# Recurrent block on 8 cores: products of zeros first, x also laid out by feature, scaled by GpSimd, another order of first steps and a split last unit

## The diff under test

- TensorE begins with 28 products of zeros (128 x 128 by 128 x 512) that nothing reads, and adds 10 more, accumulated as zeros, ahead of the second prefix tile.
- The constants and the first prefix tile come in one transfer.
- From chunk 2 on, `xnT` is made without TensorE and ScalarE. The segment's x is also given with features on partitions (`xsegT`, laid out on the host). VectorE writes the chunk's scale and offset as two columns, which go to DRAM and come back as rows sent to all partitions. GpSimd multiplies by the one and adds the other.
- The ring has 12 steps per chunk instead of 13, so the waits of several products name other evictions. In the first chunk the transpose of K (`KT`) goes ahead of V, and the transposes of chunk 1's x go between the halves of Q.
- The loads of the chunks, the rows and the stores of s stand in a new order on SyncE's queue.
- The last unit of the feed-forward part is split into two of 256 columns, and in every unit the product by s is taken from the eviction's result while ScalarE computes tanh.

```diff
+UN = [(n, c, 512) for n in range(NC) for c in (0, 512)][:-1] + [(NC - 1, 512, 256), (NC - 1, 768, 256)]
+UG = [0, 8, 16, 24, 33]
...
-    xpre = nc.dram_tensor("xpre", [128, NPT * DM], F32, kind="ExternalInput")
-    cst = nc.dram_tensor("cst", [128, NCC], F32, kind="ExternalInput")
+    cxp = nc.dram_tensor("cxp", [128, NCC + NPT * DM], F32, kind="ExternalInput")
+    xpre = cxp[:, NCC:NCC + NPT * DM]
...
-    (U_K0, U_K1, U_G0, U_G1, U_V0, U_V1, U_Q0, U_AT, U_Q1, U_XT, U_KT, U_O0, U_O1) = range(13)
+    (U_K0, U_K1, U_G0, U_G1, U_V0, U_V1, U_Q0, U_AT, U_Q1, U_KT, U_O0, U_O1) = range(12)
 
     def slot(i, u):
-        return (13 * i + u) % 4
+        return (12 * i + u) % 4
...
-        for j in range(NSL):
+        e.dma_start(out=CHB[:, 0:2 * NCC + 2048].bitcast(F32), in_=cxp[:, 0:NCC + 1024]
+                    ).then_inc(l_xt1[0], 16)
+        for j in range(1, NSL):
...
-            if j == 0:
-                e.dma_start(out=cS[:, :], in_=cst[:, :]).then_inc(l_cst, 16)
...
-        e.wait_ge(a_xh, 2)
+        e.wait_ge(a_xh, 4)
...
+        xT_chunk(2)
         e.wait_ge(a_xn, 1)
         x_chunk(2)
-        for i in range(NC + 2):
-            if i + 3 < NC:
-                e.wait_ge(a_xn, i + 2)
-                x_chunk(i + 3)
...
+        e.wait_ge(a_xn, 2)
+        x_chunk(3)
+        for c in range(2, NC):
+
+            e.wait_ge(d_ln, 2 * c - 2)
+            if c >= 4:
+                e.wait_ge(l_rb[c % 2], 16 * (c // 2 - 1))
+            e.dma_start(out=rrow[c % 2, :].rearrange("(p k) -> p k", k=2),
+                        in_=rbc[:, 2 * c:2 * c + 2]).then_inc(l_rw, 16)
+            e.wait_ge(l_rw, 16 * (c - 1))
+            if c < 4:
+                e.wait_ge(p_xt, 2)
+            else:
+                e.wait_ge(g_xt, c - 3)
+            e.dma_start(out=rB[c % 2], in_=rrow[c % 2:c % 2 + 1, :].broadcast_to([128, 256])
+                        ).then_inc(l_rb[c % 2], 16)
+            if c + 2 < NC:
+                x_chunk(c + 2)
+            if c + 1 < NC:
+                if c >= 3:
+                    e.wait_ge(g_xt, c - 2)
+                xT_chunk(c + 1)
+            if c >= 4:
+                store(c - 4)
...
         e.wait_ge(g_ms, 3)
         for i in range(1, NC + 2):
             a, o = i - 1, i - 2
+            c = i + 1
+            if c < NC:
+                e.wait_ge(l_rb[c % 2], 16 * (c // 2))
+                e.wait_ge(l_xtt[c % 2], 16 * (c // 2))
+                x3 = xtt[c % 2].rearrange("p (d n) -> p d n", n=128)
+                r3 = rB[c % 2].rearrange("p (n k) -> p k n", k=2)
+                e.tensor_tensor(x3, x3, r3[:, 0:1, :].broadcast_to([128, NDM, 128]), ALU.mult
+                                ).then_inc(g_xm, 1)
+                e.wait_ge(g_xm, c - 1)
+                e.tensor_tensor(xnT3[:, :, 128 * c:128 * c + 128], x3,
+                                r3[:, 1:2, :].broadcast_to([128, NDM, 128]), ALU.add
+                                ).then_inc(g_xt, 1)
             if a < NC:
...
-            cs = slice(NPT + c, NPT + c + 1)
-            step(v.tensor_copy(scA[:, cs], nY[:, 8:9]))
-            v.scalar_tensor_tensor(biA[:, cs], mv[:, 16:17], -1.0, nY[:, 8:9],
+            v.tensor_copy(rbc[:, 2 * c:2 * c + 1], nY[:, 8:9]).then_inc(d_ln, 1)
+            v.scalar_tensor_tensor(rbc[:, 2 * c + 1:2 * c + 2], mv[:, 16:17], -1.0, nY[:, 8:9],
                                    ALU.mult, ALU.mult).then_inc(d_ln, 1)
...
-        for q in range(2 * NC):
-            c0 = 512 * (q % 2)
-            z, th = zF[q % 2], thF[q % 2]
+        for q, (n, c0, w) in enumerate(UN):
+            z, th, sq = zF[q % 2][:, 0:w], thF[q % 2][:, 0:w], sF[q % 2][:, 0:w]
             v.wait_ge(p_y, q + 1)
             if q >= 2:
                 v.wait_ge(l_out[q % 2], 16 * (q // 2))
-            v.tensor_tensor(z, bank[4 + q % 4], b2S[:, c0:c0 + 512], ALU.add).then_inc(d_z, 1)
+            v.tensor_tensor(z, bank[4 + q % 4][:, 0:w], b2S[:, c0:c0 + w], ALU.add).then_inc(d_z, 1)
+            v.wait_ge(d_z, q + 1)
+            v.wait_ge(l_s[q % 2], 16 * (q // 2 + 1))
+            v.scalar_tensor_tensor(sq, z, 0.5, sq, ALU.mult, ALU.mult).then_inc(d_w, 1)
+            v.wait_ge(d_w, q + 1)
             v.wait_ge(a_th, q + 1)
-            v.scalar_tensor_tensor(th, th, 1.0, z, ALU.add, ALU.mult).then_inc(d_u, 1)
+            v.scalar_tensor_tensor(th, th, 1.0, sq, ALU.add, ALU.mult).then_inc(d_u, 1)
             v.wait_ge(d_u, q + 1)
-            v.wait_ge(l_s[q % 2], 16 * (q // 2 + 1))
-            v.scalar_tensor_tensor(th, th, 0.5, sF[q % 2], ALU.mult, ALU.mult).then_inc(d_w, 1)
-            v.wait_ge(d_w, q + 1)
             v.wait_ge(l_x[q % 2], 16 * (q // 2 + 1))
-            v.tensor_tensor(z, th, xF[q % 2], ALU.add).then_inc(d_o, 1)
+            v.tensor_tensor(z, th, xF[q % 2][:, 0:w], ALU.add).then_inc(d_o, 1)
...
-                a.wait_ge(g_xs, NPT + 2)
-            else:
-                a.wait_ge(d_ln, c - 1)
-            if c >= 1:
+            a.wait_ge(g_xs, NPT + 2)
...
         xT(0)
         xnorm(1)
 
+        KT(0)
+        Q(0, 0)
         xT(1)
-        Q(0, 0)
         Q(0, 1)
-        KT(0)
         sbd(0)
         for i in range(1, NC):
             o = i - 2
-            if i + 1 < NC:
-                xnorm(i + 1)
             sig(i - 1)
             Q(i, 0)
             if o >= 0:
                 asT(o, slot(i, U_AT))
             Q(i, 1)
-            if i + 1 < NC:
-                xT(i + 1)
             KT(i)
             if o >= 0:
...
             return t.matmul(o, l, r, start=start, stop=stop, skip_group_check=True)
 
 
+
+        t.wait_ge(d_zz, 1)
+        for k in range(28):
+            mm(bank[0], zz[:, 0:128], zz[:, :], True, True)
         t.wait_ge(d_cb, 1)
         for j in range(NPT):
+            if j == 1:
+                for k in range(10):
+                    mm(bank[0], zz[:, 0:128], zz[:, :], False, False)
             t.wait_ge(a_xh, j + 1)
             s0, s1 = j == 0, j == NPT - 1
...
-            t.wait_ge(a_xt, c + 1)
+            if c < 2:
+                t.wait_ge(a_xt, c + 1)
+            else:
+                t.wait_ge(g_xt, c - 1)
             for ns in range(2):
 
                 if c == 0:
                     t.wait_ge(l_wk, 16)
-                elif ns == 1:
+                elif ns == 0:
+                    t.wait_ge(a_q, 2 * c)
+                elif c >= 2:
                     t.wait_ge(a_kt, 2 * c)
                 for dm in range(NDM):
                     i = mm(ring[slot(c, U_K0 + ns)][:, :], xnT_(dm, 128 * c, 128),
...
-            t.wait_ge(a_q, 2 * c + 1)
-            k = ringb[slot(c, U_KT)]
+            if c >= 1:
+                t.wait_ge(d_v, 2 * c + 2)
+            k = ringb[slot(c, U_KT if c else U_AT)]
...
                 i = mm(psc[:, 128 * hp:128 * hp + 128], Wk_(at, 128 * hp, 128),
                        TP[at][:, 128 * hp:128 * hp + 128], at == 0, at == NDM - 1)
         i.then_inc(p_s0, 1)
+        KT(0)
         V(0, 0)
         V(0, 1)
+        Q(0, 0)
         xT(1)
-        Q(0, 0)
         Q(0, 1)
-        KT(0)
...
 
             if i >= 3:
                 t.wait_ge(a_o, 2 * (i - 3) + 1)
-            elif i == 2:
-                t.wait_ge(d_g, 2)
+            else:
+                t.wait_ge(a_q, 2 * i - 1)
             G(a, 0)
             scores(a, 1)
             if i >= 3:
                 t.wait_ge(a_o, 2 * (i - 3) + 2)
-            else:
-                t.wait_ge(a_q, 2 * i)
+            elif i == 2:
+                t.wait_ge(d_g, 2)
...
             retained(a, 3)
-            if i + 1 < NC:
-                xT(i + 1)
             KT(i)
             su(a)
             if o >= 0:
 
+                t.wait_ge(a_q, 2 * i + 1)
                 O(o, 0, slot(i, U_O0))
-                t.wait_ge(a_q, 2 * i + 2)
                 O(o, 1, slot(i, U_O1))
 
```

More of the change, by code:

```diff
@@ L56, in build_nc @@
     out = nc.dram_tensor("out", [SEG, DM], F32, kind="ExternalOutput")
+    xsegT = nc.dram_tensor("xsegT", [128, NC * DM], F32, kind="ExternalInput")
+    rrow = nc.dram_tensor("rrow", [2, 256], F32, kind="Internal")
     s_scr = nc.dram_tensor("s_scr", [SEG, DM], F32, kind="Internal")
@@ L77, in build_nc @@
     AB = SB("AB", [128, 16384], BF16)
-    HB = SB("HB", [128, 16384], BF16)
+    CHB = SB("CHB", [128, 2 * NCC + 16384], BF16)
+    cS = CHB[:, 0:2 * NCC].bitcast(F32)
+    HB = CHB[:, 2 * NCC:2 * NCC + 16384]
     EB = SB("EB", [128, 5120], F32)
-    cS = SB("cS", [128, NCC], F32)
     cB = SB("cB", [128, NPT], BF16)
@@ L89, in build_nc @@
     vE = SB("vE", [128, 10], F32)
-    d_wm = SEM("warm_ready")
+    d_wm, d_zz = SEM("warm_ready"), SEM("zeros_ready")
     nY = SB("nY", [128, 10], F32)
     nT = SB("nT", [128, 10], F32)
+    rbc = SB("rbc", [128, 2 * NC], F32)
+    zz = SB("zz", [128, 512], BF16)
     warm = SB("warm", [128, 1], F32)
@@ L115, in w1_, with w2_ @@
         return W3[:, 1024 * (k - 8) + 128 * dm:1024 * (k - 8) + 128 * dm + 128]
-    def w2_(lt, c0):
+    def w2_(lt, c0, n):
```

(109 more changed lines are left out.)

## The program it belongs to

```python
# x: (2, 8192, 1024); 16 heads of 64; 0.99 is the decay
xn = layernorm(x)
Q, K, V = xn @ Wq + bq, xn @ Wk + bk, xn @ Wv + bv
scores = Q @ K.T / 8                        # per head, causal
r = (scores * 0.99 ** (i - j)) @ V          # i >= j
s = layernorm(r) * gamma + beta
s = (s * sigmoid(xn @ Wg + bg)) @ Wo + bo
f = gelu(xn @ w1 + b1) @ w2 + b2            # 1024 -> 4096 -> 1024
out = x + s * silu(f)
```

## The kernel as it stood

| what | before |
| --- | --- |
| median of 3 runs | 893.57 us (892.94 to 894.79) |
| profiled execution: its time, and its span on the slowest core | 894.01 us, 892.4 us |
| spans of the 8 cores | 888.6 to 892.4 us |
| granted clock of TensorE, all cores | 0.998 to 0.999 |
| busy: TensorE, VectorE, ScalarE, GpSimd | 870.7, 396.6, 318.8, 157.7 us |
| chain that ended last | TensorE 96%, VectorE 1%, ScalarE 1%, DMA 1%, issue 1% |
| TensorE busy, 140 to 345 us (chunk loop) | 205.0 of 205.0 us |
| GpSimd busy there | 73.4 us |
| period of a chunk, from the chain (174.61, 195.59, 216.57) | 20.98 us |
| TensorE's waits in the first chunks: L851 for VectorE L491; L781 for ScalarE L650; L781 for ScalarE L627 | 0.9, 1.1, 0.7 us |
| GpSimd pass over 128 x 1024 (L351) | 2352 ns |
| xseg chunk, 512 KB, issue to landing: whole span; 0 to 145 us | 5.3; 19.1 us |
| DMA share: 100 to 140 us; 140 to 345 us | 1.00; 0.52 |

### Its profile

One profiled execution on the slowest core, in us unless ns is written; L12 is line 12 of the kernel. 1 busy time (PEld: TensorE's weight loads), 2 busy tenths in 40 slices (PEclk: granted clock), 3 DMA queues, 4 the chain that ended last, 5 costly groups with the idle time before them and its releaser, 6 DMA issues.

```text
span 892.4 us, 16124 instructions; the slowest of 8 cores (888.6 to 892.4 us)
## 1 busy us (share of the span) xinstructions
PE 870.7 (98%) x5980; PEld 467.2 (52%) x5980; DVE 396.6 (44%) x739; ACT 318.8 (36%) x502; POOL 157.7 (18%) x157
## 2 busy tenths in 40 slices
PE   4999999999999999999999999999999999999997
PEld 2664566666666666666544444444444444444443
DVE  5834457777777777776610144001440014300243
ACT  4731045555544554444543211441114310133100
POOL 3651022333333333343310000000000000000000
PEclk9999999999999999999999999999999999999999
DMA  8999997555455544333589143101431013410133
GB/s 274 331 156 181 218 184 123 105 110 102 101 116 102 110 96 95 73 72 72 184 286 316 40 117 108 36 1 32 111 106 36 1 36 107 114 30 0 36 107 95
DMA packets 24988, 100.81 MB, mean 113 GB/s; under 512 B 2768, under 2 KB 2896, under 8 KB 20688
## 3 DMA queue, kind: packets, MB, share of 16 engines
q1 hardware_dynamic: 21600, 69.89, 25.3%
q0 software_dynamic: 3312, 29.89, 20.7%
HBM read 110.78 MB, written 31.46 MB: 159 GB/s over the span
## 4 chain that ended last, share of the span: by engine, by line
PE 96%; DMA 1%; DVE 1%; ACT 1%; issue 1%; POOL 0%; SPq 0%; DVEq 0%; ACTq 0%; POOLq 0%
PE ring L781 59%; PE psc L781 18%; PE pR L781 17%; DMA HB<-xpre 1%; PE ring L966 1%; PE ring L851 1%; PE ring L923 1%; ACT AB L636 0%; ACT W L697 0%; ACT AB L650 0%; ACT AB L649 0%; ACT xnT L627 0%; DVE EB L541 0%; PE pR L809 0%; DVE bnst L514 0%
## 5 line engine op out<-in xcount | busy, mean ns | idle before, releaser
L781 PE MATMUL ring<-xnT,W 128*128 128x128 bf16 (+1 forms) x1792 | 228.6, 288 | 0.0
L781 PEld LDWEIGHTS ring<-xnT,W 128*128 128x128 bf16 x1792 | 133.5, 98 | 90.9 <-issue 0.5
L689 ACT ACTIVATE HB<-ring,cS 128x512 bf16<-128x512 f32 x128 | 87.9, 687 | 128.1 <-PE ring L781 128.1
L603 DVE TENSOR_TENSOR EB<-psc,EB 128x512 f32<-128x512 f32 x16 | 11.1, 691 | 266.7 <-PE psc L781 266.7
L781 PE MATMUL ring<-W,xnT 128*128 128x512 bf16 x512 | 118.5, 379 | 1.9 <-ACT AB L650 1.1
L776 ACT ACTIVATE EB<-EB 128x512 f32<-128x512 f32 x32 | 20.1, 629 | 204.3 <-DVE EB L603 204.3
L781 PEld LDWEIGHTS ring<-W,xnT 128*128 128x128 bf16 x512 | 49.2, 98 | 58.6 <-issue 2.9
L636 ACT ACTIVATE AB<-ring,cS 128x128 bf16<-128x128 f32 x128 | 36.6, 368 | 78.4 <-PE ring L781 78.4
L781 PE MATMUL ring<-WGO,xnT 128*128 128x512 bf16 x256 | 60.5, 379 | 0.0
L351 POOL TENSOR_TENSOR AB<-AB,HB 128x1024 f32<-128x1024 f32 x16 | 37.6, 2352 | 121.5 <-ACT AB L667 121.5
L781 PE MATMUL ring<-WGO,EB 128*128 128x512 bf16 x256 | 57.9, 379 | 0.0
(11 more groups left out here) (152 smaller groups left out, 1053.7 us busy)
## 6 DMA issues: line engine op xcount, KB each, us to landing
HB<-xseg SPq DMA_DIRECT2D x16, 512.0 KB, 5.3
w2b<-w POOLq DMA_DIRECT2D x8, 1024.0 KB, 10.6
EB<-xseg SPq DMA_DIRECT2D x32, 256.0 KB, 3.7
EB<-s_scr SPq DMA_DIRECT2D x32, 256.0 KB, 4.0
out<-EB SPq DMA_DIRECT2D x32, 256.0 KB, 2.4
w1b<-w POOLq DMA_DIRECT2D x6, 1024.0 KB, 10.8
W<-w1b SPq DMA_DIRECT2D x1, 6144.0 KB, 24.1
xnT<-xpre SPq DMA_DIRECT2D x4, 1024.0 KB, 29.3
```

What stands on the lines that cost most here:

```text
L603: v.tensor_tensor(z, bank[4 + q % 4], b2S[:, c0:c0 + 512], ALU.add).then_inc(d_z, 1)
L689: a.activation(HB[:, 512 * lt:512 * lt + 512], ring[hslot(k)][:, :], AF.Gelu, bias=cS[:, C_B1 + lt:C_B1 + lt + 1]).then_inc(a_h, 1)
L781: return t.matmul(o, l, r, start=start, stop=stop, skip_group_check=True)
```

## Expected

TensorE, busy for 98% of the span, was taken to bound the kernel; savings of 6.3 (transposes), 2.5 (start), 2.0 (tail) and 1.4 (first chunks' gaps) sum to 12.2 us, giving 881.4 us, range 878.5 to 885.5.

## Timing with the edit

The kernel now needs 11.5% more time.

The changed kernel takes 998.37 us (median of 6 runs, 992.17 to 1008.62) against 893.64 us before on the same chip: a ratio of 1.115, 95% interval 1.113 to 1.117. Forecast were 881.4 us.

The account below looks back on a forecast made before the run.

Parts of the forecast that it names:

- the transposes taken off its queue: Chunk loop: transposes of normalised x go for 14 of 16 chunks, 0.45 us of TensorE each, 6.3 us saved in all.
- Full pace at the start: Second to fifth prefix tile: products of zeros bring TensorE to full pace, three tiles take 5.67 instead of 8.16 us, 2.5 saved.
- the tail: Last eviction to last addition: half-wide units, with the product by s during ScalarE's work, save 2.0 of 4.0 us.
- the first steps: One-off TensorE gaps in the first chunks (0.9, 1.1, 0.7 us): first and last go, middle stays; 1.4 us saved.
- The replacement runs off the path: Chunk loop: 21.4 us from scales to the K needing them; less 4.7 of GpSimd passes, 16.7 remain for two small transfers.
- GpSimd has room for 4.7 us more per period: Chunk loop: GpSimd is busy 73.4 of 205 us, 7.5 per period, so two added passes of 2.35 us fit.
- The strongest way to end slower: Two transfers behind weight loads take 19.1 us together; 14 chunks each 2.4 us late, 34 us in all; slower given 0.06.

## Looking back

### Why the prediction was wrong

The main cause: the scales' way by DRAM takes longer than the chunk loop has room for, and it also drops GpSimd's passes onto VectorE's short chain of scales. With only these transfers left out, all passes kept, the kernel took 894.1 us, the time of before (ratio 0.9995); with them it took 998.4.

- *TensorE bounds the kernel, and the transposes taken off its queue save 6.3 us.* The transposes are gone, but with the transfers left out the fastest core took 882 us, 3.6 less than the fastest with the transposes back (885.3); the slowest lost the gain to one collision of passes and chain.
- *Full pace at the start saves 2.5 us, the tail 2.0, the first steps 1.4.* With only the way of x undone the kernel took 890.3 us against 892.7: 2.4 of these 5.9 came. The tail gave 1.7 (4.0 to 2.3 us), and of the first chunks' three waits (2.7 us) one of 1.4 was left in the changed kernel, as forecast. The start gave next to nothing. Its 2.5 us were read on the one core where tiles two to five were slowest (8.16 us, 5.6 to 6.8 on the other seven), and the 2.54 us that the ten products of zeros take themselves were put at nothing. They now take 5.6 us at full pace on every core, but the fifth begins at 19.8 to 24.0 us, no sooner than before (19.4 to 23.2).
- *The replacement runs off the path, with 16.7 us for two small transfers, since a 512 KB load lands in 5.3.* **This step failed**, in two ways. The size of a transfer was taken for its time: from the start of the write of 1 KB to the first pass behind the read of 128 KB were 35.5 us for the first chunk on the slowest core, and over all cores and chunks it was more than 16.7 us in 73 of 112. The two transfers stand in one queue with the loads of both layouts of x and the stores, beside the weights' copies in another. And 16.7 us was itself too wide. On the slowest core nine of the 14 chunks kept to it (9.5 to 16.5 us), and behind each of the nine TensorE waited 1.6 to 6.0 us for the state, 38.6 us of the 49.2. An estimate from the rows of before: passes that start when the whole 16.7 us are used lie at 236.1 to 240.8, just ahead of the K that needs them, and VectorE's next chain of scales at 237.4 to 240.4 (216.45 to 219.42, a period of 20.98 later).
- *GpSimd has room for 4.7 us more per period.* It had, by busy share, but the place of the passes counted. GpSimd works in the program's order, so its three other passes waited behind the late rows, and five in a row held up VectorE's 0.16 us instructions to some 2 us each; the chain of scales took 12.6 us instead of 3. The state came 6 us late and the next scales later still. By the same rows the chain begins 18.0 us after the last one ended (a period of 20.98 less the chain's 2.97); for the two passes to end by then the transfers have 13.3 us, and 6.2 if the three other passes (2.4 us each) have to be done as well. With no transfers, but the passes started where the chain starts, the kernel took 1023 us. So the place of the passes alone can cost the whole loss; in the changed kernel it is the rows' lateness that puts them there, since without the transfers most passes miss the chain.
- *The strongest way to end slower was late rows, at 915 us.* The mechanism was right and its size was not: it counted only the waits for the rows, and two transfers in 19.1 us. Missing were the passes' hold on VectorE, the first chunk's 23.5 us, and TensorE's lower rate after the longer of these waits (8 products of 128 x 512 in 3.62 us after a wait of 5.96; 16 of them in 3.61 at full rate), some 26 us of busy time in all.
- *How much is the hold on VectorE and how much the plain lateness* is not settled. The slowest core waited 49 us for the state and 31 for x, another 8 and 67; four cores were of the first kind (37 to 49 us for the state) and four of the second (54 to 67 for x). With passes an eighth as wide and the transfers kept, the waits for the state fell to 3.6 us, but a read then took 17.0 us at the median instead of 6.2 and the time was still 967.5. With only chunks 2 and 3 given their rows it was 978.4, so the crowded start holds about a fifth of the loss and the later chunks the rest.

### What to carry to other kernels

A value that goes through DRAM between two engines can cost far more than its bytes: here 1 KB out and 128 KB back took 9.5 to 35.5 us on one core. Budget it from the slowest small transfer beside the same loads, or find it another way. Before giving GpSimd another pass, look at which VectorE instructions will run beside it, and which of GpSimd's own passes will queue behind it; a serial chain of tiny VectorE instructions with two SBUF inputs was a bad neighbour here. Take a busy share for room only where the place of the work is free too.

### What the runs showed of the hardware

- A GpSimd pass of 2.4 us stretched VectorE instructions of 0.16 us to as much as 2.51 us; an instruction of VectorE with one SBUF operand (0.68 us) beside such a pass kept its time.
- Beside back-to-back passes about one of VectorE's short instructions was stretched by each pass: a chain of 11 took 12.6 us, five of them stretched, instead of 3.0.
- A GpSimd pass that began during a VectorE instruction with two SBUF inputs took 3.37 us instead of 2.39.
- The landing of a 1 KB write ranged from 4.7 to 19.9 us on one core, and that of a 128 KB read from 3.4 to 17.7.
